# A blur and a spectral convolution with group norms: weights loaded in parts, the averages of x1 a step later, statistics and conversions in another order

## What was changed

The weights of an image's share are loaded in four parts, at steps 0, 2, 4 and 6, where all eight transfers were issued at step 0. In TensorE's program the average of x1's means moves from step 1 to 2 and that of its squares from step 3 to 4; both are written to the bank `ps_st`, where those of x are, and no longer to `ps_ft`. Waits follow: `x_var` at step 6 now waits until VectorE has read the squares' average, and the turning of the modes waits for the copies out of `ps_ft` of the image before. VectorE's pieces move from steps 2, 3 and 5 to 3, 5 and 6; the pairs of channels whose x statistics are taken at steps 5 to 7 and 0 to 3 are dealt out otherwise (`EARLY`, `LATE`). ScalarE's square root moves from step 4 to 5. The conversion of the weights, high by ScalarE at steps 0, 2, 4, 6 and low by VectorE at 1, 3, 5, 7, is at steps 0, 1, 3, 6 and 1, 2, 4, 7 instead, and the weights' maximum, at 4 to 7 before, at 1, 2, 4, 7.

```diff
+        HIGHS, LOWS = (0, 1, 3, 6), (1, 2, 4, 7)
...
-            def weights(b, e):
-                for q in range(KQ):
-                    for r, wd in enumerate((w_re, w_im)):
-                        src = wd[:, b * WO:(b + 1) * WO, q * G:(q + 1) * G, :].rearrange("i o g k -> i o (g k)")
-                        sp.dma_start(wraw[q * C:(q + 1) * C, b * WO:(b + 1) * WO, r, :], src).then_inc(s_w[e], 16)
+            def weights(b, e, q):
+                for r, wd in enumerate((w_re, w_im)):
+                    src = wd[:, b * WO:(b + 1) * WO, q * G:(q + 1) * G, :].rearrange("i o g k -> i o (g k)")
+                    sp.dma_start(wraw[q * C:(q + 1) * C, b * WO:(b + 1) * WO, r, :], src).then_inc(s_w[e], 16)
...
-                if isinstance(b, int) and b < WLOADS and j == 0:
+                if isinstance(b, int) and b < WLOADS and j % 2 == 0:
                     wait(sp, s_w[e], WDMA * p)
-                    weights(b, e)
+                    weights(b, e, j // 2)
...
             def f2_turn(pb):
                 pe.wait_ge(s_fk, pb + 1)
-                pe.wait_ge(s_ys, YS * pb + 7)
+                wait(pe, s_m, 2 * pb)
...
-                if exists(b - 1, B) and j == 3:
+                if exists(b - 1, B) and j == 4:
+                    if isinstance(b, int) and b == WMAX:
+                        pe.wait_ge(s_wm, 4)
                     pe.wait_ge(s_ys, YS * (b - 1) + 4)
-                    pe.matmul(ps_ft[:, 192:192 + P], avg[:, :], squared[:, :], start=True, stop=True).then_inc(s_ym, 1)
+                    pe.matmul(ps_st[:, 2 * C:2 * C + P], avg[:, :], squared[:, :], start=True, stop=True).then_inc(s_ym, 1)
                 if exists(b + 1, B) and j == 6:
+                    if exists(b - 1, B):
+                        pe.wait_ge(s_ys, YS * (b - 1) + 7)
                     x_var(b + 1)
...
-                    if j == 1:
+                    if j == 2:
                         pe.wait_ge(s_bn1, C // 2 * b)
-                        wait(pe, s_m, 2 * b - 2)
-                        pe.matmul(ps_ft[:, 0:C], avg[:, :],
+                        pe.wait_ge(s_xq, min(b + 1, B) if isinstance(b, int) else b + 1)
+                        pe.matmul(ps_st[:, C:2 * C], avg[:, :],
                                   stat_1[:, 1 - e, :, :].rearrange("p c (two k) -> p k c two", two=2)[:, 1],
                                   start=True, stop=True).then_inc(s_ym, 1)
...
-                if j % 2 == 0 and (not isinstance(b, int) or CONV <= b < CONV + NCH):
-                    n = j // 2
+                if j in HIGHS and (not isinstance(b, int) or CONV <= b < CONV + NCH):
+                    n = HIGHS.index(j)
...
-                    if j == 4:
-                        act.wait_ge(s_ys, YS * pb + 8)
-                        act.activation(own_1[:, 2:3], own_1[:, 1:2], ACT.Sqrt, bias=eps[:, 1:2],
-                                       scale=float(AVG)).then_inc(s_yq, 1)
                     if j == 5:
                         act.wait_ge(s_f2, pb + 1)
                         wait(act, s_ft, pb)
                         act.copy(kstage[:, :, :].rearrange("p g n -> p (g n)"), ps_f2[:, :]).then_inc(s_fk, 1)
+                    if j == 5:
+                        act.wait_ge(s_ys, YS * pb + 8)
+                        act.activation(own_1[:, 2:3], own_1[:, 1:2], ACT.Sqrt, bias=eps[:, 1:2],
+                                       scale=float(AVG)).then_inc(s_yq, 1)
...
-            EARLY, LATE = (0, 4, 10, 16), (16, 22, 26, 28, C)
+            EARLY, LATE = (0, 6, 10, 16), (16, 22, 24, 28, C)
...
-                    if j == 2:
-                        squares(ps_ft, s_ym, s_ys, YS * pb, 2 * pb + 1, mean_1[:, :], dev, stat_1[:, 1 - e, :, :], squared)
+                    if j == 3:
+                        squares(ps_st[:, C:], s_ym, s_ys, YS * pb, 2 * pb + 1, mean_1[:, :], dev, stat_1[:, 1 - e, :, :], squared)
...
-                    if j == 5:
+                    if j == 6:
                         dve.wait_ge(s_yq, pb + 1)
...
-                if exists(pb, B) and j == 3:
+                if exists(pb, B) and j == 5:
                     dve.wait_ge(s_ym, 2 * pb + 2)
-                    dve.tensor_tensor(pick_1[:, 1, :], ps_ft[:, 192:192 + C], mask, ALU.mult).then_inc(s_ys, 1)
+                    dve.tensor_tensor(pick_1[:, 1, :], ps_st[:, 2 * C:3 * C], mask, ALU.mult).then_inc(s_ys, 1)
...
-                if isinstance(b, int) and 1 <= b <= WLOADS and j >= 4:
-                    if j == 4:
+                if isinstance(b, int) and 1 <= b <= WLOADS and j in LOWS:
+                    if j == LOWS[0]:
                         dve.wait_ge(s_w[(b - 1) % 2], WDMA * ((b - 1) // 2 + 1))
-                    share, n = 2 * 2 * GK, 4 * (b - 1) + j - 4
+                    share, n = 2 * 2 * GK, 4 * (b - 1) + LOWS.index(j)
...
-                if j % 2 == 1 and (not isinstance(b, int) or CONV <= b < CONV + NCH):
-                    n = j // 2
+                if j in LOWS and (not isinstance(b, int) or CONV <= b < CONV + NCH):
+                    n = LOWS.index(j)
```

## The computation

```python
def _gn(v, G=32, eps=1e-05):          # mean and variance of each image and channel
    B_, C_, H_, W_ = v.shape
    g = v.reshape(B_, G, C_ // G, H_, W_)
    m = jnp.mean(g, axis=(2, 3, 4), keepdims=True)
    s = jnp.var(g, axis=(2, 3, 4), keepdims=True)
    return ((g - m) / jnp.sqrt(s + eps)).reshape(v.shape)

# _L0_conv_ref(x, weight): 9 x 9 depthwise convolution, padded by 4 with the edge values

def _L1_conv_ref(x, weight_real, weight_imag):
    x_ft = jnp.fft.rfft2(x, norm='ortho')
    x_crop = x_ft[:, :, :32, :32]
    w = (weight_real + 1j * weight_imag).astype(jnp.complex64)      # 32 x 32 x 32 x 32
    out_modes = jnp.einsum('bixy,ioxy->boxy', x_crop, w)
    out_ft = jnp.zeros((Bv, OUT_C, Hv, Wv // 2 + 1), dtype=jnp.complex64)
    out_ft = out_ft.at[:, :, :32, :32].set(out_modes)
    return jnp.fft.irfft2(out_ft, s=(Hv, Wv), norm='ortho')

x = x + _L0_conv_ref(_gn(x), L0_conv_weight)       # this is x1
x = x + _L1_conv_ref(_gn(x), L1_conv_weight_real, L1_conv_weight_imag)
```

## Baseline

| what | before |
|---|---|
| median of 3 runs | 724.52 us (723.61 to 725.64) |
| profiled execution: its own time, its span | 727.55 us, 725.9 us |
| busy: TensorE, VectorE, ScalarE, GpSimd | 631.1, 526.6, 447.4, 238.0 us |
| stretch 320 to 360 us (first stage), busy of 40 us | TensorE 38.29, VectorE 35.46, ScalarE 31.31 |
| the same stretch: granted TensorE clock, DMA share | 1.00, 0.56 |
| stretch 40 to 80 us, busy of 40 us | TensorE 35.06, VectorE 28.13, ScalarE 21.39 |
| the same stretch: granted TensorE clock, DMA share | 0.96, 0.96 |
| mean granted TensorE clock | 0.956 |

### One profiled run, no edit

How to read it: one execution, slowest core, us unless ns; L and a number is a source line. 1 busy time by engine, 2 the same in 40 slices (tenths; PEclk the granted TensorE clock), 3 DMA queues, 4 the chain that set the end, 5 groups by cost and what they waited for, 6 DMA issues and landing times. The chain is left out here.

```text
span 725.9 us, 21423 instructions
## 1 busy us (share of the span) xinstructions
PE 631.1 (87%) x7539; PEld 568.1 (78%) x7539; DVE 526.6 (73%) x1322; ACT 447.4 (62%) x1030; POOL 238.0 (33%) x440
## 2 busy tenths in 40 slices
PE   5998998899998999999999999659998999888850
PEld 3687998888988889888988989558886888777740
DVE  5566988888797889989888865588883666555540
ACT  3863664655675777777777766349996665444430
POOL 0000412303304214304404403655552555444440
PEclk9999999999998999999999999959998999999995
DMA  9399698754655455555655622100002999999999
GB/s 252 92 258 254 182 247 200 218 157 139 175 143 149 133 157 153 170 148 165 172 137 155 173 89 85 52 3 4 5 5 36 201 206 206 206 206 206 206 206 173
DMA packets 161094, 111.08 MB, mean 153 GB/s; under 512 B 5001, under 2 KB 144393, under 8 KB 161033
## 3 DMA queue, kind: packets, MB, share of 16 engines
q1 hardware_dynamic: 143625, 76.70, 39.2%
q0 software_dynamic: 17408, 33.56, 25.5%
HBM read 43.13 MB, written 67.11 MB: 152 GB/s over the span
## 5 line engine op out<-in xcount | busy, mean ns | idle before, releaser
L731 ACT ACTIVATE arena<-bank,bias_x,rstd_x 128x128 f32<-128x128 f32 x512 | 192.7, 459 | 103.1 <-PE bank L547 97.8
L547 PE MATMUL bank<-arena 128*128 128x128 f32 x1024 | 144.7, 285 | 0.9 <-ACT arena L708 0.9
L561 PE MATMUL bank<-arena 128*128 128x128 f32 x1024 | 138.8, 280 | 1.7 <-DVE arena L955 1.0
L582 PE MATMUL bank<-t,arena 128*128 128x64 f32 x1024 | 130.3, 271 | 3.2 <-ACT arena L723 3.2
L561 PEld LDWEIGHTS bank<-arena 128*128 128x128 f32 x1024 | 128.0, 196 | 2.4 <-DVE arena L955 1.3
L582 PEld LDWEIGHTS bank<-t,arena 128*128 128x128 f32 x1024 | 126.0, 194 | 4.5 <-issue 3.8
L547 PEld LDWEIGHTS bank<-arena 128*128 128x128 f32 x1024 | 127.0, 195 | 1.8 <-ACT arena L708 1.0
L879 DVE BATCH_NORM_STATS2 stat_x<-arena 128x6 f32<-128x256 f32 x256 | 95.2, 418 | 28.7 <-DMA arena<-in_x_dram 28.6
L955 DVE TENSOR_TENSOR arena<-arena,bank 128x512 f32<-128x512 f32 x128 | 87.0, 680 | 37.1 <-PE bank L561 36.1
L360 POOL TENSOR_TENSOR mstage<-mstage,dc 32x1 f32<-32x1 f32 x15 | 2.7, 179 | 337.9 <-ACT mstage L764 337.9
L676 PE MATMUL bank<-wall,t 128*64 128x256 f16 x1536 | 97.5, 277 | 14.5 <-DVE wall L1050 14.5
(11 more groups left out here) (105 smaller groups left out, 705.9 us busy)
## 6 DMA issues: line engine op xcount, KB each, us to landing
arena<-in_x_dram SPq DMA_DIRECT2D x64, 512.0 KB, 4.3
out_dram<-arena SPq DMA_DIRECT2D x128, 256.0 KB, 2.5
out_dram<-wall POOLq DMA_DIRECT2D x64, 512.0 KB, 18.8
wall<-in_w_real_dram SPq DMA_DIRECT2D x16, 256.0 KB, 5.8
wall<-in_w_imag_dram SPq DMA_DIRECT2D x16, 256.0 KB, 6.5
arena<-in_tables_band_dram SPq DMA_DIRECT2D x1, 711.0 KB, 4.6
t<-in_tables_dram SPq DMA_DIRECT2D x1, 256.0 KB, 6.0
t<-in_tables_dram SPq DMA_DIRECT2D x1, 176.0 KB, 2.3
```

What stands on the lines that cost most here:

```text
L547: mm = pe.matmul(ps_1[j % 2][:, q * P:(q + 1) * P], xs[:, e, c, :], tband[:, 0, c, :], start=True, stop=True)
L561: mm = pe.matmul(ps_2[k][:, q * W:(q + 1) * W], v[:, k, q, :], tband[:, 1, Q * jk + q, :], start=True, stop=True)
L582: mm = pe.matmul(ps_f1[:, q * 2 * MODES:(q + 1) * 2 * MODES], x1[:, (j - FL) % 4, q, :], fh, start=True, stop=True)
L731: ac = act.activation(v[:, j % 2, q, :], ps_1[j % 2][:, q * P:(q + 1) * P], ACT.Identity, bias=bias_x[:, e, c:c + 1], scale=rstd_x[:, e, c ...
```

## Expected

TensorE was taken to set the pace until about 460 us, losing time to small waits for VectorE. The sum was 724.5 - 20.9 of waits + 8 given back = 711.6 us, predicted as 712 us, range 705 to 720.

## Measured

The kernel now needs 3.0% less time.

The changed kernel takes 704.2 us (median of 4 runs, 700.48 to 705.3) against 725.08 us for the kernel before beside it: ratio 0.9702, 95% interval 0.9669 to 0.9736, so 3% faster.

A forecast was written before the change was run, and what follows sets the result against it.

The forecast's parts named there:

- TensorE sets the pace, and its idle time is its wait for x1's two averages, 20.9 us in all: Until about 460 us, TensorE's waits for x1's averages, 5.7 + 5.0 + 10.2 us, were the upper bound of the gain.
- VectorE's stand for loads of x lies behind those waits: VectorE is late partly from standing 16.3 us early for x; at 309.78 it idled 1.37 us before statistics L552 needs.
- The averages a step later give VectorE 3.3 us more: Asking for x1's first average a step later gives VectorE about 3.3 us more to deliver the statistics.
- Weights in four parts bring nothing: Loading weights in four parts removes an early burst, but the last part lands shortly before VectorE's step 1; priced at nothing.
- 8 us are given back at the variance product of x and by VectorE's lag: L502's new wait for the last reading of ps_st, plus VectorE's lag against a faster TensorE, costs 8 us in all.
- The near tie: At L502, statistics ahead of ps_st's reading end at 322.72, L502 ran at 322.71: 0.2 to 0.5 us wait an image.

## Afterwards

### Why the prediction was wrong: right direction, wrong part

**The main cause of the gain.** The kernel became 3% faster (704.2 against 725.08 us) because VectorE no longer stands for loads of x in the midst of its program. It stood 28.6 us for them before and 2.6 us after, and TensorE, which waits for VectorE's statistics of x1 a little later, waited 20.9 us for them before and 3.5 after. Two parts of the change did it. Dealing the statistics of x so that the last eight channels are asked for at step 2 and not at step 1 took the kernel alone to 710.7 us (ratio 0.9827). Loading the weights in four parts, which keeps a burst of eight transfers from going out ahead of the loads of x, took that kernel on to 698.9 us (ratio 0.964). That it is the stand, and not the order of the work, was shown by putting back the wait alone into the kernel with the new dealing: 724.3 us, ratio 0.9979, with an interval that takes in 1. The time of one image in the later part of the stage follows: 26.64 us before, 25.29 with the new dealing, 26.62 with the wait put back. For the first 8 images the traces do not show it (220.7, 214.3 and 214.9 us).

**Why a stand off the critical engine costs.** The chain in an image of the kernel before, timeline of all engines:

```profile
304.20 0.69 DVE L955 TENSOR_TENSOR arena<-arena,bank 128x512 f32<-128x512 f32 x1
...
305.61 0.40 SPq L412 DMA_DIRECT2D arena<-in_x_dram  x1
...
309.78 0.43 DVE L879 BATCH_NORM_STATS2 stat_x<-arena 128x6 f32<-128x256 f32 x1 [1.37 <-DMA arena<-in_x_dram]
...
311.86 0.20 DVE L894 TENSOR_TENSOR squared<-dev,stat 128x32 f32<-128x32 f32 x1
```

The last load of an image can be issued only when the addition of step 7, which reads the same buffer, is done (304.20 + 0.69); it goes out at 305.61 and VectorE goes on at 309.78, 4.2 us later. The old order asked 1.37 us too soon in this image. The load is used for an image to come and nothing needs its statistics then, but behind it in VectorE's program stand the squares that TensorE needs, and behind TensorE's product with them everything else. A product of 0.4 us that waited 1.1 us went with an image longer by 1.3 us (26.62 us a period with the stand, 25.29 without). The Trainium skill, "TensorE: Matmul & The Clock Gate", section "Step-by-step: what each phase is for", says that matmuls stay in program order and only weight loads are pulled ahead. The traces agree with that.

**Step by step.**

- *TensorE sets the pace, and its idle time is its wait for x1's two averages, 20.9 us in all.* Right: after the change 3.5 us of it are left, and the period of an undisturbed image fell from 26.64 to 25.42 us, 1.22 us, against the 1.1 us read from the waits.
- *VectorE's stand for loads of x lies behind those waits.* Right, and with the stand gone TensorE's waits in the later images went too, the averages left in place. But the prediction called it a part of the cause and gave the extra step for the averages the first place. It also took the piece behind the stand of 1.37 us for the statistics that TensorE's product needs; that piece takes statistics of x, which nothing waits for then, and the squares of x1 come behind it.
- *The averages a step later give VectorE 3.3 us more.* This step failed. With that part alone the kernel was slower, 729.0 us (ratio 1.0086). Early the wait mostly moved, 8.5 us at the squares' average from 40 to 200 us; later it ended, but the period fell by 0.54 us only (26.10), and the passage at the end of the stage grew from 15.6 to 21.2 us. With everything but the new dealing it took 726.0 us (1.0016). A step won in time is soon filled: by the stand, and by the conversions that the change puts ahead of the squares. With the old dealing and the averages later, TensorE waited 8.3 us for the squares from 200 to 440 us with the new order of conversions, and 0.5 us with the old. Beside the two parts that work, the later averages and the new order of conversions did no good: 698.9 us without them, ratios 0.964 and 0.970, whose intervals meet narrowly.
- *Weights in four parts bring nothing.* This step failed too. They are worth 3.4 us in the full change (707.6 without; 5 us by the ratios) and about 12 us beside the dealing alone (710.7 to 698.9, on different chips; 0.9827 to 0.964 by the ratios, which is 14 us). In the kernel with the new dealing and the burst, VectorE still stood 14.8 us for loads of x from 40 to 200 us; in parts, 2.2 us. The median time from issue to landing of a load of x hardly moved (5.2 and 5.3 us from 20 to 140 us): what went are the long stands, of 6.4 us at the most with the burst and a single one of 2.2 us in parts. Whether the loads were held by their order in the queue or by shared engines is not shown.
- *8 us are given back at the variance product of x and by VectorE's lag.* Mis-sized, and in the wrong place. The near tie was read rightly in kind: the product now starts just after the masked product before it has ended. But the idle time there rose by 2.0 us in all (0.4 to 2.4), and the image by 0.13 us (25.42 against 25.29 us for the kernel without it). What was not seen is the end of the stage. The passage from the last statistics of x1 to the mixing takes 20.5 to 21.2 us in all four kernels with the averages a step later and 15.6 to 17.0 in the four without: about 4 us. Against the kernel with the two parts that work (17.0 us), some 1.5 us of the full change's 20.9 are the later start of the column modes' product. Some 1.8 us, an estimate, are the square root that moved with the averages behind ScalarE's copy: VectorE went on 1.6 us after ScalarE's copy of the turned modes had ended, where it had gone on 0.2 us before that copy's end.
- *The clock was left out of the sum.* Before, the granted clock from 40 to 400 us lost an estimated 8.4 us of full-speed time, after it 3.6. So up to 4.8 us of the 26.6 gained in the first stage came with the clock, most plainly in one image of the kernel before, which took 30.7 us where its neighbours took 26 to 27: TensorE waited 2.3 us for the squares, and the clock fell to 0.60 over the next 7 us. The Trainium skill, "TensorE: Matmul & The Clock Gate", section "Terms", puts the penalty of time spent throttled at about that time times (1 - K/N), which is half at the lower of the two levels. By that rule the mean clock of the kernel before would be an estimated 16.8 us at 1.2 GHz, costing 8.4; the rows here give the mean clock alone.

So the forecast of 712 us had 20.9 us of waits, of which 17.4 came true, and took back 8 us, where the costs met were some 2 us at the variance product and 5 at the end of the stage, 7 in all. That these two totals are near is luck, as 5 of the 7 us lay where the prediction had not looked. The rest of the gain is up to 4.8 us of clock, and smaller waits that were in no term. The time fell 0.8 us below the low end of its range, and the range was narrow for a sum whose cause had been laid to the wrong part.

What stays open: the new order of the conversions was not tried by itself, so the 4.5 us by which the full change trails the kernel with only the two parts (0.0062 of 725 us) are those of the later averages and that order together; the passage to the mixing (3.9 us) and the longer period (0.13 us an image) would account for all of it. As the intervals meet, the 4.5 us are not clear of noise. And in the kernel with the later averages alone, the period of 26.10 us is only partly explained by waits that the profile names.

### What to carry to other kernels

Before giving a late engine more time, ask what it was itself standing on: VectorE's program is worked off in order here, so a wait for data that nobody needs yet, placed ahead of a result that somebody does, can cost as much as if it were on the path (here 1.3 us an image). Place each use of a load behind the results that others wait for, or as late as the time from its issue to its landing asks (here 4.2 us from issue, with the issue itself tied to the buffer coming free), and split bursts that share its queue. And look at the end of a pipelined stage apart: asking for a result a step later cost 0.13 us an image where other work filled the step, and some 4 us after the last image, where nothing did.

### What the runs showed of the hardware

A short wait of TensorE can cost more than its length. In the kernel before, TensorE waited 2.3 us for the squares, until 229.50:

```profile
222.00:226.00 4.00, 3.72 (x34) 3.75 (x34) 2.52 (x7) 3.24 (x11) 3.64 (x11) 1.00 0.93 257
226.00:230.00 4.00, 1.70 (x13) 1.51 (x13) 2.61 (x9) 2.82 (x7) 0.57 (x2) 0.84 0.05 11
230.00:237.00 7.00, 7.00 (x41) 7.00 (x41) 5.53 (x13) 1.91 (x6) 0.00 (x0) 0.60 0.54 150
237.00:241.00 4.00, 4.00 (x28) 2.55 (x28) 1.93 (x9) 1.99 (x5) 0.00 (x0) 1.00 0.62 177
```

TensorE was busy 1.70 of 4 us, and then, though busy all the time, it ran at a mean clock of 0.60 for 7 us, which is 0.40 x 7 = 2.8 us of full-speed time on top of the wait. The load behind it was a slow one: issued at 221.75, it let VectorE go on at 227.18, 5.4 us later, after a stand of 2.62 us, while the DMA share was 0.93 from 222 to 226. In an image of the kernel before in which the same load took 4.2 us, TensorE's wait stayed near 1 us and the granted clock at 1.00.
